# Layer 1's two convolutions with bf16 edge counts and three bf16 addends for each fp32 row

## Chip, cores and metric

The kernel runs on one core of one Trainium2 chip. The metric is the device time of a run in microseconds; runs of the kernel before took 3559.46 to 3566.12 us, with a median of 3564.37 us over 3 runs.

## What is computed

The reference is a chain of four graph layers over 3125 nodes of 256 features and 50000 edges that are sorted by their destination. After each layer the result is added to x and normalized. Only layer 1, a pair of graph convolutions, is computed otherwise by the change:

```python
def _gcn_conv(x, row, col, w, b, num_nodes):
    h = x @ w
    deg = jax.ops.segment_sum(jnp.ones_like(col, dtype=h.dtype), col, num_segments=num_nodes)
    dinv = jnp.where(deg > 0, jax.lax.rsqrt(deg), 0.0)
    norm = dinv[row] * dinv[col]
    msg = h[row] * norm[:, None]
    out = jax.ops.segment_sum(msg, col, num_segments=num_nodes)
    return out + b
...
h = _gcn_conv(x, row, col, w1, b1, num_nodes)      # 256 -> 300, row and col hold self loops too
h = jax.nn.relu(h)
out = _gcn_conv(h, row, col, w2, b2, num_nodes)    # 300 -> 256
...
x = _layernorm(x + _L0_gnn_ref(x, L0_gnn_weight, edge_weight1, src, dst, edge_type_16), axis=-1)
x = _layernorm(x + _L1_gnn_ref(x, edge_index, L1_gnn_w1, L1_gnn_b1, L1_gnn_w2, L1_gnn_b2), axis=-1)
```

## The kernel before

The program is a row of phases with a barrier of all engines between them: preparation, the transform by relation (`transform_by_relation`), layer 0's edges (`layer0_edges`), a norm, layer 1 (`layer1_convolutions`), a norm, and then layers 2 and 3.

Nodes are cut into NL = 25 blocks of P = 128. Layer 0's phase handles 98 groups of four edge tiles. In each group TensorE multiplies bf16 one-hot matrices of sources and destinations (`count`, the lines of group `l_counted`) and so gets, in PSUM, how many edges go from every source node to 16 destinations; that is done twice in a group, ScalarE copies each result into `counts` in SBUF as fp32 (`evacuate`, L787), and SyncE stores a full row of counts into the DRAM table `adjacency_table` (25 rows of 128 x 3200 numbers). Beside that, GpSimd gathers the edges' rows (L773), ScalarE scales them (L802), TensorE sums them and VectorE adds the sums to `acc` (L1008). The loop runs over 8 groups in one trip.

Layer 1 is then two products of the adjacency with a 3200 x 256 matrix. TensorE computes row n of the product (`conv`, L1155) as 25 matmuls, one for each source block b: the 128 x 128 block of counts is the stationary operand, and 256 fp32 columns of `acc` move through it. Rows 0 to 24 are the first convolution, rows 25 to 49 the second. They alternate between two PSUM banks, `summed`. In the first convolution the work on the row before stands between thirds of a row: `turn` (2 transposes, L1165), `hide` (6 fp32 matmuls of 128 columns, L1176), `bring_back` (3 of 256 columns, L1185). ScalarE takes the row out (`y`, L1124), and VectorE scales what comes back into the right operand of the second convolution (L1103). Ahead of all of it VectorE makes the 25 blocks of the first operand (L1095, one multiplication each) and then adds a bias to all of x in one instruction (L1100). In the second convolution VectorE adds each finished row into `acc` (L1109). SyncE reads each row of counts in five pieces, three rows ahead at most; a row waits for its bank (`y_set` or `out_set`) at its first block.

An fp32 matmul of the program stands as two MATMUL and two LDWEIGHTS records in the trace, a bf16 one as one of each.

## Time and profile before

| | |
|---|---|
| median of 3 runs | 3564.37 us (3559.46 to 3566.12) |
| the profiled execution | 3552.78 us, span 3551.3 us |
| TensorE, share of the span busy | 76% |
| VectorE, ScalarE, GpSimd | 47%, 26%, 34% |
| granted TensorE clock, mean | 0.827 of full speed |
| layer 1's convolutions | from about 1051 to 1670 us |

The busy shares are means over phases with different limits, so each phase has to be read by itself: first its place in the span, then what TensorE and the other engines do there.

### The profile page before, as it was taken

The page shows a single profiled execution, that of the slowest core. Times are in us where ns is not written, and L with a number is a line of the kernel's source. Part 1 is how long each engine was busy: PE and PEld are TensorE (multiplying, and loading weights), DVE is VectorE, ACT ScalarE, POOL GpSimd, SP SyncE. Part 2 cuts the span into 40 slices and gives each one's busy share as a digit, 9 for nine tenths or more (in the row PEclk, how much of TensorE's full clock was granted, in tenths as well). Part 3 has the DMA queues.
Part 4 walks back from the last instruction along what each step waited for, and adds up shares of the span by engine and source line. Part 5 has one row for each costly group of instructions (what it writes and reads, how often), then busy time and mean ns, then how long its engine had stood idle before and what let it go on. Part 6 is the DMA issues. An engine that isn't in the chain of part 4 may idle for free. (4 is left out here: it accounts for less than half of the span.)

```text
span 3551.3 us, 54356 instructions
## 1 busy us (share of the span) xinstructions
PE 2695.2 (76%) x11696; PEld 1462.8 (41%) x11697; DVE 1679.5 (47%) x4386; ACT 940.0 (26%) x1995; POOL 1222.5 (34%) x1194
## 2 busy tenths in 40 slices
PE   5999766666649999997869999989935983554440
PEld 2444211221128888886323333338833221222220
DVE  3444466666660000002138888851164766544437
ACT  1222245544421111000225555543311001111111
POOL 0000266666620000000137777730012502777760
PEclk9999866767669999999989999999977995555555
DMA  4343544444444333442368999950004643333331
GB/s 149 156 166 160 190 150 161 152 150 146 153 135 151 111 130 112 151 159 80 121 207 262 263 263 263 263 150 0 0 3 119 181 113 93 95 97 100 100 86 38
DMA packets 211694, 495.33 MB, mean 139 GB/s; under 512 B 52956, under 2 KB 92899, under 8 KB 204916
## 3 DMA queue, kind: packets, MB, share of 16 engines
q0 software_dynamic: 69056, 205.60, 19.8%
q1 hardware_dynamic: 131284, 225.38, 19.7%
q10 hardware_dynamic: 11104, 61.94, 4.3%
q14 instruction: 206, 1.69, 0.1%
q8 instruction: 44, 0.72, 0.1%
HBM read 373.05 MB, written 119.73 MB: 139 GB/s over the span
## 5 line engine op out<-in xcount | busy, mean ns | idle before, releaser
L1155 PE MATMUL l_summed<-acc,l_counts 128*128 128x256 f32 x2500 | 553.4, 380 | 33.1 <-DMA l_counts<-adjacency_table 33.1
L1155 PEld LDWEIGHTS l_summed<-acc,l_counts 128*128 128x128 f32 x2500 | 472.3, 190 | 96.1 <-DMA l_counts<-adjacency_table 33.5
L1396 POOL DMA_INDIRECT l2e_from_src<-message_src_table,src x392 | 376.7, 961 | 277.1 <-POOLq L1392 104.9
L773 POOL DMA_INDIRECT l_ring<-relation_table,src_type x392 | 384.7, 981 | 208.5 <-ACT l_rows L802 130.6
L1570 PE MATMUL l2e_edge_sum<-l2e_w_mix,l2e_mix 128*128 128x512 f32 x776 | 360.2, 607 | 26.5 <-DMA l2e_w_mix<-message_dst_table 26.5
L389 PE MATMUL rel_pair<-rel_weights,rel_x_t 128*128 128x512 f32 x832 | 359.8, 596 | 21.9 <-DMA rel_x_t<-in_x_t 21.9
L2255 POOL DMA_INDIRECT l3a_near_ring<-attention_table,src x196 | 211.5, 1079 | 330.7 <-PE l3a_bank L2415 179.6
L1405 ACT ACTIVATE l2e_hidden<-l2e_hidden 128x512 f32<-128x512 f32 x392 | 242.1, 630 | 250.1 <-DVE l2e_hidden L1476 248.3
L1476 DVE TENSOR_TENSOR l2e_hidden<-l2e_edge_sum,l2e_from_src 128x512 f32<-128x512 f32 x392 | 255.7, 686 | 9.5 <-PE l2e_edge_sum L1570 3.7
L389 PEld LDWEIGHTS rel_pair<-rel_weights,rel_x_t 128*128 128x128 f32 x832 | 158.9, 191 | 222.1 <-issue 222.1
L1267 POOL MEMSET acc<- 128x13312 f32 x1 | 11.2, 11192 | 684.8 <-POOLq L611 684.8
L1570 PEld LDWEIGHTS l2e_edge_sum<-l2e_w_mix,l2e_mix 128*128 128x128 f32 x776 | 140.2, 190 | 247.6 <-issue 148.9
L2255 POOL DMA_INDIRECT acc<-attention_table,src x168 | 187.5, 1116 | 51.2 <-issue 51.2
L2415 PE MATMUL l3a_bank<-l3a_slots,l3a_fold 128*128 128x264 f32 x196 | 121.6, 724 | 98.7 <-ACT l3a_slots L2302 50.7
L926 DVE TENSOR_SCALAR l_dst_hot<-iota_h,l_keys 128x400 bf16<-128x400 f16 x588 | 194.1, 330 | 0.0
L839 PE MATMUL l_counted<-l_dst_hot,l_src_hot 128*128 128x400 bf16 x196 | 91.4, 466 | 135.0 <-issue 99.9
L802 ACT ACTIVATE l_rows<-l_ring,weight 128x256 f32<-128x256 f32 x392 | 168.2, 496 | 30.1 <-DMA l_ring<-relation_table,src_type 30.0
L787 ACT ACTIVATE l_counts<-l_counted 128x400 f32<-128x400 f32 x196 | 98.4, 503 | 247.7 <-PE l_counted L852 246.6
L1103 DVE TENSOR_SCALAR acc<-l_back,dinv 128x256 f32<-128x256 f32 x25 | 12.1, 484 | 317.1 <-PE l_back L1185 317.1
L885 PE MATMUL l_total<-l_slots,l_fold 128*128 128x257 f32 x196 | 90.4, 552 | 79.1 <-ACT l_slots L794 51.1
L924 DVE TENSOR_SCALAR l_src_hot<-iota_h,l_keys 128x128 bf16<-128x128 f16 x588 | 149.0, 253 | 0.2 <-issue 0.2
L852 PE MATMUL l_counted<-l_dst_hot,l_src_hot 128*128 128x400 bf16 x392 | 144.9, 467 | 0.0
(373 smaller groups left out, 3617.0 us busy)
## 6 DMA issues: line engine op xcount, KB each, us to landing
l_counts<-adjacency_table SPq DMA_DIRECT2D x250, 320.0 KB, 5.1
relation_table<-acc ACTq DMA_DIRECT2D x26, 2048.0 KB, 6.4
adjacency_table<-l_counts SPq DMA_DIRECT2D x25, 1600.0 KB
l3a_row_bytes<-edge_byte_table SPq DMA_DIRECT2D x98, 192.0 KB, 3.4
l2e_dst_all<-dst_by_group_table SPq DMA_DIRECT2D x98, 128.0 KB
l2e_mix<-in_edge_attr_t SPq DMA_DIRECT2D x98, 128.0 KB
l2e_w_mix<-message_dst_table SPq DMA_DIRECT2D x98, 128.0 KB
message_src_table<-l2t_rows SPq DMA_DIRECT2D x26, 256.0 KB
```

The lines of the kernel that those rows point to most:

```text
L389: last = pe.matmul(banks[b][:], x_t[:, h, k, :], st.rel_weights[:, b, :, k, :], start=(k == 0), stop=(k == KC - 1))
L773: pool.indirect_dma_start(ring[:, t % RING, :], None, st.rel_rows, bass.IndirectOffsetOnAxis(ap=st.src_type[:, t:t + 1], axis=0)).then_inc ...
L802: act.activation(rows[:, k, 0:D], ring[:, k, :], ACT.Copy, scale=st.weight[:, bass.ds(g * GROUP + k % GROUP, 1)]).then_inc(scaled, 1)
L852: last = pe.matmul(bank[:, 0:COUNTS], src_hot[:, slot, v, :], dst_hot[:, slot, v, :], start=False, stop=(v == VISITS - 1))
L924: dve.tensor_scalar(src_hot[:, slot, v, :], st.iota_h[:, 0:P], keys[:, u % 2, h, 0, v:v + 1], None, ALU.is_equal)
L926: last = dve.tensor_scalar(dst_hot[:, slot, v, :], st.iota_h[:], keys[:, u % 2, h, 1, v:v + 1], None, ALU.is_equal)
L1155: last = pe.matmul(bank[:, 0:D], counts[:, n % KEPT, b, :], st.acc[:, of:of + D], start=(b == 0), stop=(b == NL - 1))
L1396: pool.indirect_dma_start(from_src[:, k, :], None, st.src_rows, bass.IndirectOffsetOnAxis(ap=st.src[:, t:t + 1], axis=0)).then_inc(src_in[ ...
L1405: act.activation(hidden[:, k, :], hidden[:, k, :], ACT.Relu).then_inc(relued, 1)
L1476: dve.tensor_tensor(hidden[:, k, :], edge_sum[k % GROUP][:], from_src[:, k, :], ALU.add).then_inc(all_added, 1)
L1570: pe.matmul(edge_sum[k][:], mix[:, h, k * P:(k + 1) * P], w_mix[:, h, :], start=True, stop=True).then_inc(attr_summed, 1)
L2255: pool.indirect_dma_start(rings[g % LAPS][:, t % GROUP, :], None, st.gat_rows, bass.IndirectOffsetOnAxis(ap=st.src[:, t:t + 1], axis=0)).t ...
```

## The change

Counts are stored as bf16, in a table of half the bytes; whole numbers up to 129 are kept exactly that way where the counts stay that small. Whether they do is decided on the chip: `crowded_nodes` compares the destinations of edges that are 128 apart, two more small matmuls sum that, and `flags` makes the number `heavy_i`. Each engine reads it in layer 0 and in layer 1 (`heavy_flag`, a load into a register) and branches: where it is 1, layer 0 writes an fp32 table too and layer 1 runs the program of before; where it is 0, layer 1 runs a new program. The branch stands in layer 0's loop on ScalarE, once for each evacuation, and on SyncE.

The new program of layer 1 cuts each fp32 operand row into three bf16 addends whose sum is the fp32 number: high, mid and low. A block of a row is then two bf16 matmuls with the same counts: 512 columns (high and mid) and 256 columns (low, onto the half of high). So a bank holds two halves, which are added when the row is taken out (`take_y` on ScalarE, then `add_y` on VectorE; two instructions on VectorE in the second convolution). VectorE and ScalarE take the operand apart: for each block of the first, three instructions on VectorE and two on ScalarE; for each of the second, five on VectorE. Rows 0 and 1 are computed together, block by block, and the work on row n-2 (not n-1) stands between the thirds of row n.

```diff
@@ layer0_edges
-        counts = sb("counts", [P, 2, NL, P])
+        counts, counts_f = sb("counts", [P, 2, NL, P], BF16), sb("counts_f", [P, 2, NL, P])
@@ evacuate (ScalarE)
                     place = FINE * (2 * (u % SLOT) + h)
+                    act.sem_inc(turn, 1)
+                    with act.If(heavy > 0):
+                        if u % SLOT == 0 and h == 0:
+                            act.wait_ge(heavy_stored[u // SLOT], 16 * it)
+                            act.sem_inc(turn, 1)
+                        act.activation(counts_f[:, u // SLOT, :, place:place + FINE],
+                                       counted[h][:, 0:COUNTS].rearrange("p (b d) -> p b d", b=NL), ACT.Copy).then_inc(heavy_set, 1)
@@ flags (VectorE)
                 link(dve.tensor_single_scalar(st.is_unsorted[:], banks[PAIRS - 1][:, 0:1], 1.0, ALU.min))
+                link(dve.tensor_single_scalar(st.is_heavy[:], banks[PAIRS - 1][0:1, 1:2], 1.0, ALU.min))
+                dve.tensor_copy(st.heavy_i[:], st.is_heavy[:])
@@ layer1_convolutions, VectorE
+            def take_first_apart():
+                for i in range(NL + 2):
+                    if i < NL:
+                        dve.tensor_scalar(whole[:, i % SCRATCH, :], st.x[:, D * i:D * (i + 1)], st.dinv[:, i:i + 1], None,
+                                          ALU.mult).then_inc(whole_set, 1)
+                    if 1 <= i <= NL:
+                        b = i - 1
+                        dve.wait_ge(high_set, b + 1)
+                        dve.tensor_tensor(rest[:, b % SCRATCH, :], whole[:, b % SCRATCH, :], first_parts[:, b, 0:D],
+                                          ALU.subtract).then_inc(rest_set, 1)
+                    if i >= 2:
+                        b = i - 2
+                        dve.wait_ge(mid_set, b + 1)
+                        dve.tensor_tensor(first_parts[:, b, 2 * D:PARTS], rest[:, b % SCRATCH, :], first_parts[:, b, D:2 * D],
+                                          ALU.subtract).then_inc(parts_set, 1)
+            def bf16_parts():
+                take_first_apart()
+                shift_x()
+                add_y(0)
+                add_y(1)
+                for w in range(NL):
+                    take_second_apart(w)
+                    if w + 2 < NL:
+                        add_y(w + 2)
@@ TensorE
+            def bf16_block(n, b):
+                bank, parts = summed[n % 2], (first_parts if n < NL else second_parts)[:, b, :]
+                if b % HALF == 0:
+                    pe.wait_ge(halves_in[n % SLOTS][b // HALF], 16 * (n // SLOTS + 1))
+                if n < 2:
+                    pe.wait_ge(parts_set, b + 1)
+                elif n == NL:
+                    pe.wait_ge(back_set, b + 1)
+                edges = few_counts[:, n % SLOTS, b, :]
+                if b < NL - 1:
+                    pe.matmul(bank[:, 0:2 * D], edges, parts[:, 0:2 * D], start=(b == 0), stop=False)
+                    pe.matmul(bank[:, 0:D], edges, parts[:, 2 * D:PARTS], start=False, stop=False)
+            def bf16_conv(n, low, high):
+                if low == 0 and 2 <= n < NL + 2:
+                    pe.wait_ge(y_set, n - 1)
+                elif low == 0 and n >= NL + 2:
+                    pe.wait_ge(out_set, n - NL - 1)
+                for b in range(low, high):
+                    bf16_block(n, b)
+            def bf16_program():
+                third = NL // 3
+                for b in range(NL):
+                    bf16_block(0, b)
+                    bf16_block(1, b)
+                for n in range(2, NL):
+                    bf16_conv(n, 0, third)
+                    turn(n - 2)
+                    bf16_conv(n, third, 2 * third)
+                    hide(n - 2)
+                    bf16_conv(n, 2 * third, NL)
+                    bring_back(n - 2, back_read)
+                bf16_conv(NL, 0, 6)
+                turn(NL - 2)
+                bf16_conv(NL, 6, 9)
+                hide(NL - 2)
+                turn(NL - 1)
+                bf16_conv(NL, 9, 14)
+                bring_back(NL - 2, back_read)
+                hide(NL - 1)
+                bf16_conv(NL, 14, 20)
+                bring_back(NL - 1, back_read)
+                bf16_conv(NL, 20, NL)
+                for n in range(NL + 1, 2 * NL):
+                    bf16_conv(n, 0, NL)
```

On TensorE, in the first convolution, the program before has these rows (one row of counts: 25 matmuls in three stretches, with the work on the row before between them):

```order
L1155 MATMUL l_summed<-acc,l_counts 128x256 x8
L1165 MATMUL l_turned<-ident,l_y 128x128 x2
L1155 MATMUL l_summed<-acc,l_counts 128x256 x8
L1176 MATMUL l_hidden<-l_y_t,l_w 100x128 x6
L1155 MATMUL l_summed<-acc,l_counts 128x256 x9
L1185 MATMUL l_back<-l_w,l_z_t 128x256 x3
```

The changed program has at the same place, around the first transposes (`l_few_counts` are the bf16 counts, and `acc` holds the three addends):

```order
L1353 MATMUL l_summed<-acc,l_few_counts 128x512
L1354 MATMUL l_summed<-acc,l_few_counts 128x256
L1319 MATMUL l_turned<-ident,l_y 128x128 x2
L1353 MATMUL l_summed<-acc,l_few_counts 128x512
L1354 MATMUL l_summed<-acc,l_few_counts 128x256
```

So one fp32 matmul has become two bf16 ones, and the transposes stand at the same third of a row, of a row one further back.

On VectorE, at the start of layer 1, before:

```order
L1092 RECIPROCAL dinv<-l_std 128x26
L1095 TENSOR_SCALAR acc<-x,dinv 128x256 x25
L1100 TENSOR_TENSOR x<-x,l_b 128x6656
L1103 TENSOR_SCALAR acc<-l_back,dinv 128x256 x25
```

And after (the three rows at the end repeat until all 25 blocks are taken apart; the instruction over x and the first sums `y` come behind them):

```order
L1165 RECIPROCAL dinv<-l_std 128x26
L1248 REGISTER_ALU
L1248 COMPARE_AND_BRANCH
L1176 TENSOR_SCALAR l_whole<-x,dinv 128x256 x2
L1181 TENSOR_TENSOR l_rest<-l_whole,acc 128x256
L1176 TENSOR_SCALAR l_whole<-x,dinv 128x256
L1181 TENSOR_TENSOR l_rest<-l_whole,acc 128x256
L1186 TENSOR_TENSOR acc<-l_rest,acc 128x256
```

Each block has one instruction before, and three now, of which two wait for ScalarE.

## Rows read from the trace of the kernel before

**Rows 1.** The page, costliest groups: busy us, mean ns, idle before

```profile
L1155 PE MATMUL l_summed<-acc,l_counts 128*128 128x256 f32 x2500 | 553.4, 380 | 33.1 <-DMA l_counts<-adjacency_table 33.1
L1155 PEld LDWEIGHTS l_summed<-acc,l_counts 128*128 128x128 f32 x2500 | 472.3, 190 | 96.1 <-DMA l_counts<-adjacency_table 33.5
L1176 PE MATMUL l_hidden<-l_y_t,l_w 128*100 128x128 f32 x300 | 36.9, 273 | 0.5 <-ACT l_y_t L1128 0.5
L1176 PEld LDWEIGHTS l_hidden<-l_y_t,l_w 128*100 128x100 f32 x300 | 35.6, 167 | 2.5 <-ACT l_y_t L1128 0.7
```

**Rows 2.** Windows of layer 1's second half: PE, PEld, DVE, ACT, POOL, clock, DMA

```profile
1410.00:1660.00 250.00, 250.00 (x1160) 220.09 (x1159) 11.62 (x24) 0.00 (x0) 0.00 (x0) 1.00 0.43 145
```

**Rows 3.** Timeline, one adjacency row of the first half to the next

```profile
1353.44 3.62 PE L1155 MATMUL l_summed<-acc,l_counts 128*128 128x256 f32 x16
...
1367.06 3.62 PE L1155 MATMUL l_summed<-acc,l_counts 128*128 128x256 f32 x16
```

**Rows 4.** Timeline, start of the convolutions: start us, us

```profile
1051.81 2.25 SPq L1077 DMA_DIRECT2D l_counts<-adjacency_table  x5
...
1052.79 6.66 DVE L1095 TENSOR_SCALAR acc<-x,dinv 128x256 f32<-128x256 f32 x25
...
1054.81 16.15 PE L1155 MATMUL l_summed<-acc,l_counts 128*128 128x256 f32 x66 [33.10 <-DMA l_counts<-adjacency_table]
...
1063.52 7.09 DVE L1100 TENSOR_TENSOR x<-x,l_b 128x6656 f32<-128x6656 f32 x1 [4.08 <-DMA l_b<-in_L_b]
...
1067.63 0.47 ACT L1124 ACTIVATE l_y<-l_summed,dinv 128x256 f32<-128x256 f32 x1 [15.23 <-PE l_summed L1155]
```

**Rows 5.** Window at the start: eighth value is the granted clock

```profile
1057.00:1058.00 1.00, 1.00 (x4) 0.73 (x4) 1.00 (x5) 0.00 (x0) 0.00 (x0) 0.50 1.03 386
```

**Rows 6.** One line of layer 0, bf16: ns min/median/max

```profile
L852 PEld LDWEIGHTS l_counted<-l_dst_hot,l_src_hot x392: 95/106/152, 417.2 to 1015.7; 128*128 128x128 bf16 x196
L852 PE MATMUL l_counted<-l_dst_hot,l_src_hot x392: 329/496/541, 417.3 to 1016.0; 128*128 128x400 bf16 x196
```

**Rows 7.** Groups by form: prices on VectorE

```profile
L1737 DVE TENSOR_TENSOR acc<-acc,x x26 | 11.0, 425 | 6.2 <-DVE acc L1734 6.2
...
L1103 DVE TENSOR_SCALAR acc<-l_back,dinv 128x256 f32<-128x256 f32 x25 | 12.1, 484 | 317.1 <-PE l_back L1185 317.1
```

**Rows 8.** Timeline, a group of layer 0

```profile
702.91 1.70 ACT L802 ACTIVATE l_rows<-l_ring,weight 128x256 f32<-128x256 f32 x4
...
704.49 0.83 PE L852 MATMUL l_counted<-l_dst_hot,l_src_hot 128*128 128x400 bf16 x2
...
705.01 0.49 DVE L1008 SCALAR_TENSOR_TENSOR acc<-l_total,l2g_this_window,acc 128x257 f32 x1 [0.37 <-issue]
...
705.36 0.50 ACT L787 ACTIVATE l_counts<-l_counted 128x400 f32<-128x400 f32 x1 [0.75 <-PE l_counted L852]
```

**Rows 9.** The branch behind L840, on TensorE's queue

```profile
L840 PEldq COMPARE_BRANCH  x196: 77/208/342, 416.8 to 1014.6; - x196
```

**Rows 10.** Timeline, end of layer 0 and start of its norm

```profile
1023.19 1.39 DVE L1035 MEMSET l_counts<- 128x1600 f32 x1 [0.28 <-issue]
...
1024.66 0.34 SPq L763 DMA_DIRECT2D adjacency_table<-l_counts  x1
...
1031.27 1.28 ACT L697 ACT_TABLE_LOAD   x1 [13.27 <-PEq L726]
```

**Rows 11.** Timeline, end of the convolutions and start of the norm

```profile
1669.08 0.48 DVE L1109 SCALAR_TENSOR_TENSOR acc<-l_summed,dinv,x 128x256 f32<-128x256 f32 x1 [10.31 <-PE l_summed L1155]
...
1670.98 8.59 DVE L656 BATCH_NORM_STATS2 ln_stats<-acc  x26 [1.41 <-PEq L1046]
```

**Rows 12.** Reads of the flag for layer 3

```profile
L1879 DVEq TENSOR_LOAD <-unsorted_i x1: 317/317/317, 2714.1 to 2714.1; - x1
```

**Rows 13.** Timeline, the phase that the flag skips

```profile
2711.76 0.21 DVE L1874 COPY highest_src<-logits 128x104 f32<-128x104 f32 x1
...
2718.78 0.22 DVE L2434 COPY l3a_at_node<-logits 128x104 f32<-128x104 f32 x1 [6.81 <-PEq L1887]
```

## The prediction on record

> **What bounds the kernel now.** I read the page's costliest groups first. The matmuls of L1155 lead it: 553 us of TensorE in 2500 records, 1250 fp32 matmuls [rows 1]. Then I read stretches of layer 1, because the page's shares average over phases. In the second half TensorE is busy for all of 250 us at full granted clock (1.00, which is 2.4 GHz), VectorE for 12 us, ScalarE not at all, and the DMA engines are used to 0.43 [rows 2]. So TensorE alone sets the end there: 250 us over 1160 records is 215.5 ns a record, 431 ns a block, 10.78 us a row of 25 blocks. In the first half a row starts 13.62 us after the one before [rows 3]; the 2.84 us above 10.78 are the transposes and small matmuls, which the change leaves in fp32. A column that moves through once at 2.4 GHz takes 0.417 ns; 215.5 ns is 256 columns twice (213.3 ns) and 2.2 ns.
>
> **A block.** The new block moves 512 and 256 columns once each: 213.3 + 106.7 + 2 x 2.2 = 324 ns, 8.11 us a row. That bf16 moves one column a cycle is shown in layer 0: two matmuls of 400 columns stand in 0.83 us where one takes about 0.50 [rows 6, 8], so the second starts 0.33 us after the first, which is 400 columns at 1.2 GHz. The open point is the weight loads. Their number stays 2500, but the slot shrinks from 215 ns to 107 ns for half of them. A bf16 load of 128 columns takes 95 to 152 ns, median 106 [rows 6]. Two rows say that the load's duration needn't fit the slot: fp32 loads of 190 ns lie behind 215 ns slots without cost, and for L1176 loads of 167 ns belong to matmuls that follow each other at 36.9 / 300 = 123 ns [rows 1]. I take them as hidden. Bounds: 0, and 2 x 106 = 212 ns a block if none of it is hidden.
>
> The Trainium skill (TensorE: Matmul & The Clock Gate, LDWEIGHTS) gives a load's time as its columns over 1.2 GHz, 107 ns here, exactly the slot of the 256-column matmul. The trace's median of 106 ns agrees with the figure; by it the load would just be covered and the sum would be the same, with no reserve.
>
> **The start.** Before, VectorE makes the operands at 6.66 / 25 = 0.27 us a block and TensorE runs from 1054.81 [rows 4]. Row 0 is taken out at 1067.63, so it took 12.8 instead of 10.8 us: the clock stood at 0.50 in the first microseconds [rows 4, 5], which cost 2 us. Now a block takes on VectorE 0.27 us and two subtractions, and on ScalarE two copies at 1.70 / 4 = 0.43 us [rows 8]. A subtraction of 256 numbers lasts 0.425 us [rows 7]; back to back, as L1100 does 6656 numbers in 7.09 us [rows 4], 256 take 0.27 us, and I add 0.06 for its start: 0.33. So VectorE needs 0.93 and ScalarE 0.86 us a block. I take 0.95 with the waits between them (bounds 0.86, where only the engines' throughput counts, and 1.3, where nothing overlaps on VectorE). The last addend is ready about 25 us after 1053, at 1078. TensorE needs 0.65 us for the two rows' blocks and waits for the addends; rows 0 and 1 end at about 1078.5.
>
> What is late next: `add_y(0)` stands on VectorE behind the instruction over x of 7.09 us [rows 4], which nothing hides now. Row 2 needs row 0's bank, so it waits for `y_set`: 1078 + 7.1 + 0.5 = 1085.7. TensorE has by then been idle for 7 us, and I charge another 2 us at the half clock: 1087.7. The load of the counts is shorter than this (0.8 MB a row, and 386 GB/s flow at the start [rows 5]).
>
> **The steady rows.** A row n of 2 to 24 takes 8.11 + 2.84 = 10.95 us, 23 of them 251.9: 1339.6. VectorE's chain for a row is one evacuation from PSUM (0.484 [rows 7]), four dependent instructions of up to 0.425, and `add_y`, 0.484: 2.7 us, some 3 with its waits, where 10.95 are there. ScalarE has five instructions as before.
>
> Row 25 holds the work on two rows, 8.11 + 2 x 2.84 = 13.8 us, and its last block waits for the last `take_second_apart`: `bring_back(24)` ends about 12.5 us into the row, 2.5 us of VectorE follow, so 15.4: 1355.0. Twenty-four rows of 8.11 then end at 1549.6. Two dependent evacuations on VectorE (0.484 each, with about 0.2 before) end at 1550.9. Before, this was 1669.08 + 0.48 = 1669.56 [rows 11]. Gain 118.7 us.
>
> **Around it.** The end of layer 1 now jumps over the fp32 program on every engine. A barrier without a jump takes 1.4 us [rows 11]; the phase that the other flag skips takes 7.0 us, with a DMA store ahead of it [rows 13]. The price is 0 to 5.6 us; I take 3, since TensorE jumps while VectorE finishes. A read of the flag takes 0.32 us [rows 12], once on the path: 0.3. The flag's making adds a small dependent instruction or two at the transform's end, 0.3 (0 to 1.3 if the comparison of all edges isn't hidden by TensorE).
>
> In layer 0 ScalarE gets a branch before each of 196 evacuations. A branch on TensorE's queue takes 77 to 342 ns, median 208 [rows 9]. In a plain group ScalarE idles 0.75 us before L787, and VectorE's L1008 waits for no result [rows 8]; this slack takes two branches, so I charge 2 us in all (0 to 12 in the likeliest case). The last store of counts halves: it is issued at 1024.66 after a 1.39 us memset, and the norm starts at 1031.27 [rows 10]; half the memset and some 2 us of transfer are saved, -2.5 (0 to -3.5).
>
> **The sum** against the profiled execution: -118.7 + 3 + 0.3 + 0.3 + 2 - 2.5 = -115.6, so 3552.8 becomes 3437.2. The median of the runs shown lies 11.6 us above this execution; with the same step it becomes 3448.8, and I say 3449.
>
> **Rivals.** (1) The branches lie on layer 0's path. Against it stands the slack above; for it, ScalarE stands between TensorE's sums and VectorE's additions in each group, and the loop's slowest groups have no reserve. 196 x 0.208 = 41 us, 67 at 0.342: time 3490 to 3515. 8%.
> (2) The other side: weight loads are not hidden at the short slots. With x ns a load the block costs 324 + 2x. The change has 107 ns a block of reserve, less 17 us of start and end (14 ns a block): it decides at 46 ns a load. With 106 ns it would be 1250 x 212 = 265 us worse than the sum, about 3714. For it: no row shows a 107 ns slot with bf16 loads at full clock. Against it: both fp32 groups above. 3% past the point, 4% for a part of it (say 20 ns a load, +50, 3499).
> (3) TensorE doesn't keep the full clock, or a wait appears in each steady row, for `y_set` or the halves of the counts. One microsecond a row gives 48 us, 3497. The DMA needs 0.8 MB in 8.1 us, less than before in bytes a microsecond. 3%.
> (4) The flag is 1, and the fp32 program runs. Then layer 1 stays as it is, and layer 0 gets 196 more evacuations of 0.50 us [rows 8]: 3567 to 3660. There are 16 edges for a node on average, so 1%.
> (5) Faster than forecast, under 3428: the addends come quicker and the jump is free. 3%.
>
> **How the numbers follow.** The likeliest case, 78%, reaches from 3430 to 3468 by its bounds: 0.86 to 1.3 us a block at the start (-2 to +9), the jump (-3 to +3), layer 0 (-2 to +10), the median's own spread (3 us either way). To leave out no more than 2 in 10 I go from 3428 to 3482. A change of 0.2% (7 us) is about what a measurement tells here. Faster 0.95, same 0.01, slower 0.04 (rivals 2 and 4).
>
> **What would show it.** In the changed trace: second-half rows 8.1 us apart (8.1 confirms the hidden loads, 10 or more refutes them); first-half rows 10.95 apart; TensorE idle some 7 us before row 2, released by ScalarE's or VectorE's `y`; the addends at 0.95 us a block; granted clock 1.00 from there; layer 0's phase no longer than 2 us more; a gap of about 4 us ahead of the norm's first instruction. The prediction is wrong if the row pitch is above 8.5 us, if layer 0's loop grows by over 15 us, or if a steady row waits.

## The result: 3408.35 us, and the profile after

The changed kernel took a median of 3408.35 us over 4 runs (3405.21 to 3412.21), where the kernel before took 3561.91 us beside it (3557.25 to 3566.12, 4 runs): a ratio of 0.9572 with a 95% interval of 0.9556 to 0.9588. The forecast was 3449 us, with a range of 3428 to 3482, so the sign was right and the gain larger than the range allowed. Measured again later, the same kernel took 3404.05 us (0.9581, 0.9566 to 0.9595).

The page of the changed kernel, its costliest groups and its issues of transfers, has these lines for layer 1 and for the stores of counts:

```profile
L1354 PE MATMUL l_summed<-acc,l_few_counts 128*128 128x256 bf16 x600 | 165.8, 276 | 40.4 <-DVE acc L1186 31.9
...
L1353 PE MATMUL l_summed<-l_counts,l_few_counts 128*128 128x512 bf16 x574 | 189.5, 379 | 0.0
...
L1354 PE MATMUL l_summed<-l_counts,l_few_counts 128*128 128x256 bf16 x600 | 163.6, 273 | 1.4
...
adjacency_table<-l_counts SPq DMA_DIRECT2D x25, 800.0 KB
```

The 2500 fp32 records of [rows 1] have become 600 of 512 columns and 600 of 256 in each half (of L1353 the trace lacks 33 records in the first half and 26 in the second; the last block of each row has two lines of its own), and a store has 800 KB, where before it had 1600.

Windows of the changed kernel, with the columns of [rows 2]: the start of layer 1 while operands are taken apart, four microseconds at the begin of row 2 and four a little later, the steady rows of the first half, and those of the second:

```profile
1031.00:1052.00 21.00, 18.40 (x93) 9.25 (x94) 20.85 (x68) 16.54 (x45) 0.00 (x0) 0.84 0.36 109
...
1060.00:1064.00 4.00, 4.00 (x14) 1.93 (x14) 0.00 (x0) 0.00 (x0) 0.00 (x0) 0.50 0.01 5
1065.00:1069.00 4.00, 4.00 (x31) 2.96 (x29) 0.00 (x0) 0.38 (x1) 0.00 (x0) 1.00 0.00 0
...
1064.00:1290.00 226.00, 224.54 (x1418) 155.94 (x1445) 46.38 (x120) 36.03 (x104) 0.00 (x0) 1.00 0.22 73
1330.00:1520.00 190.00, 188.74 (x1148) 114.28 (x1170) 22.36 (x47) 0.00 (x0) 0.00 (x0) 1.00 0.29 96
```

TensorE is still the one engine that is busy throughout (188.74 of 190 us, clock 1.00), as in [rows 2]. VectorE's timeline in the second half gives the row: two outputs 8.13 us apart, where a row of [rows 2] took 10.78.

```profile
1402.22 0.48 DVE L1222 SCALAR_TENSOR_TENSOR acc<-l_summed,dinv,x 128x256 f32<-128x256 f32 x1 [7.12 <-PE l_summed L1357]
...
1410.35 0.48 DVE L1222 SCALAR_TENSOR_TENSOR acc<-l_summed,dinv,x 128x256 f32<-128x256 f32 x1 [7.12 <-PE l_summed L1357]
```

The start of layer 1, after the last addend (answers to [rows 4]):

```profile
1051.09 0.99 DVE L1186 TENSOR_TENSOR acc<-l_rest,acc 128x256 bf16<-128x256 f32 x2
1051.99 7.09 DVE L1171 TENSOR_TENSOR x<-x,l_b 128x6656 f32<-128x6656 f32 x1
1058.99 0.87 DVE L1191 SCALAR_TENSOR_TENSOR l_y<-l_summed,dinv,l_y 128x256 f32<-128x256 f32 x2
...
1059.93 0.42 PE L1354 MATMUL l_summed<-acc,l_few_counts 128*128 128x256 bf16 x1 [6.90 <-DVE l_y L1191]
```

TensorE stands idle for 6.90 us and is released by `add_y`, which stood behind the instruction over x. The window from 1060 shows the clock that this cost: 0.50, the level of 1.2 GHz, and from 1065 again 1.00.

The end of layer 1, where every engine jumps over the fp32 program (answers to [rows 11]):

```profile
1524.10 0.48 DVE L1222 SCALAR_TENSOR_TENSOR acc<-l_summed,dinv,x 128x256 f32<-128x256 f32 x1 [7.12 <-PE l_summed L1357]
1524.62 0.48 DVE L1225 SCALAR_TENSOR_TENSOR acc<-l_summed,dinv,acc 128x256 f32<-128x256 f32 x1
1526.66 3.69 DVE L667 BATCH_NORM_STATS2 ln_stats<-acc  x11 [1.56 <-PEq L1089]
```

The end of layer 0 (answers to [rows 10]):

```profile
1000.26 0.72 DVE L1069 MEMSET l_counts<- 128x800 uint32 x1
1001.06 0.35 SPq L782 DMA_DIRECT2D adjacency_table<-l_counts  x1
1005.89 1.28 ACT L708 ACT_TABLE_LOAD   x1 [11.31 <-PEq L737]
```

**Where the time went, part by part.** Each part is read in the two profiled executions, 3551.3 and 3410.7 us of span.

```
part (from, to)                               before    after     difference  forecast
ahead of layer 0's loop (first l_fold)         417.00    417.94     +0.9       +0.3
layer 0's loop (first to last l_fold)          603.6     580.0     -23.6       +2
last l_fold to layer 1's first (in_edges)       31.2      29.1      -2.1       -2.5
layer 1 (in_edges to its last output)          617.7     498.1    -119.6     -118.4
all after it (jump, layers 2 and 3)           1881.7    1885.6      +3.9       +3
sum                                           3551.3    3410.7    -140.5     -115.6
```

`l_fold` is VectorE's instruction on the fold matrix (L968 before, L1002 after), one for each of the 98 groups; in_edges is the copy at 1051.86 and at 1026.97. The forecast's +0.3 for the flag's read is in layer 1's. Almost the whole difference to the sum stands in one line: 25.6 us in the loop of layer 0. The profile taken in the second measurement of the same kernel has 574.5 us for that loop and 498.0 for layer 1, and two kernels of the experiments below that leave layer 0 as it is have 570.5 (the instruction over x moved) and 583.2 (three matmuls a block). So the loop varies by some 13 us from one execution to another, still only half of the 25.6. Layer 1 takes 496.8 to 498.3 us in the eight profiles of kernels with the changed layer 1 untouched.

**Inside a trip of layer 0's loop.** From `l_fold` to `l_fold` the mean group of a trip takes, in us (12 trips, and 11 jumps back for the eighth):

```
group of the trip        1     2     3     4     5     6     7     8 (across the jump back)
before                 4.67  5.84  4.66  6.47  5.61  5.44  4.82  12.34
after                  4.69  5.72  4.83  5.90  5.71  5.38  4.96  10.68
```

Two groups changed: the eighth (1.66 x 11 = 18.3 us) and the fourth (0.58 x 12 = 7.0 us). In these two SyncE's stores of a full row of counts are issued. The timeline around one jump back shows it, of the kernel before and then of the changed one:

```profile
510.71 0.33 SPq L759 DMA_DIRECT2D adjacency_table<-l_counts  x1
...
516.14 0.10 PEld L839 LDWEIGHTS l_counted<-l_dst_hot,l_src_hot 128*128 128x128 bf16 x1 [4.12 <-issue]
...
521.57 0.29 DVE L968 TENSOR_TENSOR l_fold<-iota,l2g_slot_row 128x128 f32<-128x128 f32 x1 [7.32 <-issue]
```

```profile
510.28 0.34 SPq L773 DMA_DIRECT2D adjacency_table<-l_counts  x1
...
513.69 0.10 PEld L873 LDWEIGHTS l_counted<-l_dst_hot,l_src_hot 128*128 128x128 bf16 x1 [3.02 <-issue]
...
519.08 0.29 DVE L1002 TENSOR_TENSOR l_fold<-iota,l2g_slot_row 128x128 f32<-128x128 f32 x1 [5.95 <-issue]
```

TensorE goes on 5.43 us after the store's issue before and 3.41 us after; VectorE 10.86 and 8.80. "issue" names no releaser: the engine waits for nothing that the profile shows as work. What the profile does show is the DMA queues. Before, from 0.5 us behind the issue (511.21 to 516.71) and in the half microsecond that follows:

```profile
q1 hardware_dynamic: 144, 1.64, 81.0%
q0 software_dynamic: 125, 0.33, 15.5%
...
q0 software_dynamic: 57, 0.17, 94.7%
q14 instruction: 1, 0.01, 3.9%
```

And after, 510.78 to 514.28 and the half microsecond that follows:

```profile
q1 hardware_dynamic: 144, 0.82, 56.0%
q0 software_dynamic: 70, 0.22, 31.1%
...
q0 software_dynamic: 42, 0.12, 68.9%
q14 instruction: 1, 0.01, 4.9%
```

q1 is the store (144 packets, 1.64 or 0.82 MB), q0 are GpSimd's gathers, and q14 brings instructions. While these two stores' packets run, no packet of instructions is seen, and one comes behind them. Before, it is so at all 11 jumps back: the first packet comes 0.1 to 1.0 us behind the end of the store. After, it is so at ten of the 11 (0.1 to 1.9 us behind); at one a packet comes inside the store's time. The gathers pause too: of their 125 packets before, 24 lie in the first microsecond of the window and 101 in its last 1.5. On the mean of the 11 stores before they move 3 KB in a half microsecond from 1.5 to 4.5 us behind the issue, and after 4 to 5 KB from 2 to 3 us, where it is some 40 to 50 KB in the microsecond ahead of the issue. Packets of instructions, counted by half microseconds from each store's issue and added over the 11 stores:

```
                     0 to 3   3 to 3.5  3.5 to 4  4 to 4.5  4.5 to 5.5  5.5 to 6  6 to 6.5  6.5 to 7
before (q14)           0         0         0         0          0          1         9         1
after (q14)            0         1         3         6          2          0         2         5
```

The store's own packets end at 5.7 to 6.0 us behind the issue before, and at 3.0 to 4.2 after. The next `l_fold` stands on average 11.0 us behind the issue before and 9.0 after.

### The profile page after: what moved, and what is told of

Read it like the earlier page. It is cut to its first block and busy times, and to the rows that moved or that the text cites. A ratio compares the mean times of both kernels' runs of the same rounds, so it can differ in the third digit from the quotient of the medians.

```text
span 3410.7 us, 54868 instructions
## 1 busy us (share of the span) xinstructions
PE 2566.0 (75%) x11641; PEld 1234.7 (36%) x11701; DVE 1756.2 (51%) x4590; ACT 957.0 (28%) x2045; POOL 1227.3 (36%) x1194
## 5 line engine op out<-in xcount | busy, mean ns | idle before, releaser
L1354 PE MATMUL l_summed<-acc,l_few_counts 128*128 128x256 bf16 x600 | 165.8, 276 | 40.4 <-DVE acc L1186 31.9
L1353 PE MATMUL l_summed<-acc,l_few_counts 128*128 128x512 bf16 x567 | 194.0, 386 | 2.5 <-DMA l_few_counts<-adjacency_table 2.0
L1353 PE MATMUL l_summed<-l_counts,l_few_counts 128*128 128x512 bf16 x574 | 189.5, 379 | 0.0
L873 PE MATMUL l_counted<-l_dst_hot,l_src_hot 128*128 128x400 bf16 x196 | 91.8, 468 | 110.6 <-issue 67.3
L820 ACT ACTIVATE l_counts<-l_counted 128x400 bf16<-128x400 f32 x196 | 98.5, 503 | 250.5 <-PE l_counted L886 246.1
L1354 PE MATMUL l_summed<-l_counts,l_few_counts 128*128 128x256 bf16 x600 | 163.6, 273 | 1.4
```

The lines of the kernel that those rows point to most:

```text
L1353: pe.matmul(bank[:, 0:2 * D], edges, parts[:, 0:2 * D], start=(b == 0), stop=False)
L1354: pe.matmul(bank[:, 0:D], edges, parts[:, 2 * D:PARTS], start=False, stop=False)
```

## The experiments

The leading theory after the result, theory A in the expectations, is that layer 0 got shorter because each of the loop's stores has half the bytes, and that the store next to the jump back carries most of it. Its rival is that something else in the changed code does it: the new branches, the bf16 copies or where the code lies. Other runs test terms of layer 1. Each expectation stands as it was written before its run. A ratio is to the kernel before as measured beside the run, because that kernel itself had medians of 3561.91, 3556.51, 3557.79 and 3553.86 us on the four occasions; a time of one occasion less a time of another can be off by some 8 us. Where a run has no ratio, it was run once and its profile is read.

**Each store of the changed loop issued twice**, the second time into a table of its own, so that the loop stores the bytes of before (the waits for a store, not shown, then wait for both):

```diff
                                  counts[:, s, :, :].rearrange("p b d -> p (b d)")).then_inc(stored[s], 16)
+                    sp.dma_start(st.counts_again[bass.ds(2 * it + s, 1), :, :].rearrange("w p f -> p (w f)"),
+                                 counts[:, s, :, :].rearrange("p b d -> p (b d)")).then_inc(stored[s], 16)
```

> The changed kernel, with each of the 24 stores of counts in layer 0's loop issued twice (the copy goes to a table of its own, so a pair moves the 1.6 MB of the kernel before). Theory A (the smaller store is what made layer 0 24 us shorter, mostly because code for the jump back at the end of a trip, and other transfers, no longer stand behind 1.6 MB): the additions of layer 0, first to last, take 600 to 606 us instead of 580.0, the group across the jump back about 12.3 us instead of 10.7, the whole run 20 to 25 us longer than the changed kernel. Theory B (the new code on ScalarE and SyncE, its branches and other phase, did it): 578 to 583 us, no change.

It took 3440.05 us (3437.68 to 3442.11), 0.9674 (0.9658 to 0.969): 31.7 us more than the changed kernel, 25.5 by the two profiled executions, where 20 to 25 had been expected. Layer 0's loop took 606.7 us, and its groups 4.70, 5.80, 4.74, 6.55, 5.28, 5.56, 4.89 and 12.62 us, the pattern of before. The waits of layer 0's loop (430 to 990 us; total, times, longest) in the kernel before, in the changed one, and in this one:

```profile
DVE l_fold L968 <- issue: 117.7, 52, 8.2
...
PEld l_counted L839 <- issue: 97.9, 81, 4.7
```

```profile
DVE l_fold L1002 <- issue: 93.2, 56, 6.6
...
PEld l_counted L873 <- issue: 70.7, 88, 3.3
```

```profile
DVE l_fold L1006 <- issue: 122.7, 52, 8.1
```

VectorE's idle time for "issue" falls by 24.5 us with the change, about the 23.6 us of the loop, and comes back with the bytes. That the two are so close is partly chance: with the store moved in the kernel before (below) the same idle time is 105.4 us, less than the 117.7, and the loop is longer.

**The kernel before with half the bytes.** Of each row of counts 13 of 25 blocks are stored in the loop, and layer 1 reads the first ten blocks again in place of the rest, so its counts are others; nothing of the change is in it.

```diff
-                    sp.dma_start(st.counts[bass.ds(2 * it + s, 1), :, :].rearrange("w p f -> p (w f)"),
-                                 counts[:, s, :, :].rearrange("p b d -> p (b d)")).then_inc(stored[s], 16)
+                    sp.dma_start(st.counts[bass.ds(2 * it + s, 1), :, 0:P * 13].rearrange("w p f -> p (w f)"),
+                                 counts[:, s, 0:13, :].rearrange("p b d -> p (b d)")).then_inc(stored[s], 16)
...
-                                 st.counts[n % NL, :, PIECE * P * p:PIECE * P * (p + 1)]).then_inc(counts_in[n % KEPT][p], 16)
+                                 st.counts[n % NL, :, PIECE * P * (p % 2):PIECE * P * (p % 2 + 1)]).then_inc(counts_in[n % KEPT][p], 16)
```

> The kernel before, with 13 of the 25 blocks stored for each row of counts in the loop, 0.83 MB instead of 1.6 MB; layer 1 reads the same number of bytes as before, but from the first ten blocks alone, so layer 1's values are others (this part of the computation is changed). Nothing of the new code is in it. Theory A: layer 0 takes 580 to 584 us instead of 603.6, the run is 18 to 25 us shorter than before. Theory B: no change, within 3 us.

3525.46 us (3520.56 to 3530.52), 0.9911 (0.9894 to 0.9927), beside 3556.51 for the kernel before: -31.1 us, of which the loop explains 23.1; the two profiled spans are 25.5 apart. The loop took 580.5 us, its eighth group 10.88 and its fourth 5.85. So the gain of layer 0 comes without any new code, and the rival falls.

**The changed kernel without ScalarE's branches.** The 196 branches in `evacuate`, and what they guard, are left out:

```diff
-                    act.sem_inc(turn, 1)
-                    with act.If(heavy > 0):
-                        if u % SLOT == 0 and h == 0:
...
```

> The changed kernel without the branch ahead of each evacuation on ScalarE (the fp32 evacuation for a set flag is left out, the flag is 0 on this input). Theory A, and my first estimate for the branches (2 us in all): layer 0 within 3 us of 580.0, the run within 4 us of the changed kernel. Theory B: layer 0 goes back towards 604 us. A rival of the prediction (branches on the path at 0.2 us each): layer 0 becomes 20 to 40 us shorter, so that the store's gain was even larger.

3406.72 us (3405.63 to 3409.3), 0.958 (0.9564 to 0.9596); loop 576.4 us, where the changed kernel had 580.0 and 574.5 in its two profiles. In the trace of the changed kernel such a branch (L814, 196 times) takes 45 to 55 ns on ScalarE's queue. What 196 branches cost is within this scatter: at most a few microseconds. The branches on SyncE were left in.

**Which of the two stores.** Only the second store of a trip (`s` is 1, the one beside the jump back) is issued twice; in another kernel only the first, with `s in (0,)`:

```diff
+                    if s in (1,):
+                        sp.dma_start(st.counts_again[bass.ds(2 * it + s, 1), :, :].rearrange("w p f -> p (w f)"),
+                                     counts[:, s, :, :].rearrange("p b d -> p (b d)")).then_inc(stored[s], 16)
```

> The changed kernel with only the second store of each trip (the one issued just ahead of the jump back) issued twice. If the place beside the jump back is what counts (theory A): the group across the jump back takes 12.3 to 12.6 us as in the kernel before, the other groups stay as in the changed kernel, additions of layer 0 from first to last about 602 us. If a byte costs the same wherever it is moved (A2): about 593 us, half of the 26.7 us that both stores cost.

> The changed kernel with only the first store of each trip (issued in the middle of the trip) issued twice. Theory A: the jump back stays at 10.7 us, the fourth interval of a trip goes from 5.90 to about 6.5 us, and layer 0 takes 586 to 588 us. A2: about 593 us.

With the second store doubled the run took 3429.02 us; the eighth group went from 10.68 to 12.57 us and no other by more than 0.21; the loop took 599.6 us. With the first doubled it was 3414.85 us; the fourth group went from 5.90 to 6.58, the eighth stayed at 10.6, and the loop took 584.4. One profile's loop says little here (583.2 is found with nothing changed in layer 0), but the groups do: in the five profiles with the changed stores left alone the eighth takes 10.49 to 10.99 us and the fourth 5.66 to 5.90. So 0.8 MB more costs 1.9 us at each jump back and 0.7 us in the middle of the trip, and nothing that is seen elsewhere.

**The second store one group later.** If the store costs so much because it stands beside the jump back, it should cost less behind it.

```diff
-                    sp.wait_ge(evacuated, 2 * TURN * it + 2 * SLOT * (s + 1) + 2)
+                    sp.wait_ge(evacuated, 2 * TURN * it + 2 * SLOT * (s + 1) + 2 + (2 if s else 0))
```

> The changed kernel, with the second store of each trip issued after the first group of the next trip is evacuated, so past the jump back and its fetch of code. Theory A: the group across the jump back loses what the 0.8 MB still cost there, about as much as the first halving gave (1.7 us a trip): 9 us instead of 10.7, layer 0 about 560 us, the run 15 to 22 us shorter than the changed kernel. If only the bytes in all count, wherever the store stands (theory A2: less competition for the gathers): the store costs the same elsewhere, layer 0 within 4 us of 580.

3403.59 us (3397.37 to 3406.17), 0.9567 (0.9551 to 0.9583), loop 572.5 us: a miss. The eighth group fell to 9.76 us, by 0.92, and the first rose by 0.28; the 7 us that are left of this over 11 trips are within the scatter of the loop, and the run is no better than the changed kernel's second measurement. The expectation took the whole lengthening beside the jump back as the store's; it is 0.9 us for 0.8 MB.

**Two groups later, in the changed kernel and in the one before** (`+ (4 if s else 0)` in the same line):

> The changed kernel, with the second store of each trip issued after the second group of the next trip is evacuated. In the first try at a late store it was issued at 467.85 us of that run, while VectorE's wait at the jump back went on to 470.25, so it still stood ahead of part of VectorE's fetch. Theory A: now nothing of the store is beside the fetch; the group across the jump back takes 8.8 to 9.3 us (9.76 with the first try, 10.7 in the changed kernel), layer 0 565 us or less, if the store costs less beside ordinary groups. A2 (the bytes cost the same anywhere): layer 0 570 to 580 us.

> The kernel before with only that: the second fp32 store of each trip issued two groups later. Theory A: the group across the jump back falls from 12.3 to 9 to 9.5 us, as in the changed kernel with the same move, since the store's size no longer matters there; layer 0 falls from 603.6 to 565 to 580 us and the run gets 25 to 38 us shorter than before, more than the halved store gave (31 us). A2: no change in layer 0, within 5 us.

The changed kernel with it took 3410.74 us (3408.09 to 3416.22), 0.96 (0.9585 to 0.9615), with a loop of 579.5 us, where theory A had 565 or less and A2 570 to 580: the eighth group again 9.76, but the third rose from 4.83 to 5.85, so the 10 us won are given back. The kernel before with it took 3564.63 us (3560.51 to 3568.84), 1.0031 (1.002 to 1.0041), with a loop of 612.2 us: 0.3% slower, where theory A had expected a gain and A2 no change. Its groups took 4.56, 6.79, 6.06, 6.78, 6.12, 5.61, 4.68 and 10.00 us. The eighth fell by 2.34, the second and the third rose by 0.95 and 1.40, and the fourth and the fifth by 0.3 and 0.5. The timeline of this kernel around one moved store:

```profile
477.48 0.37 SPq L759 DMA_DIRECT2D adjacency_table<-l_counts  x1
...
478.95 0.96 POOL L773 DMA_INDIRECT l_ring<-relation_table,src_type  x1 [3.10 <-ACT l_rows L802]
...
482.17 0.29 DVE L968 TENSOR_TENSOR l_fold<-iota,l2g_slot_row 128x128 f32<-128x128 f32 x1 [2.00 <-issue]
482.22 0.10 PEld L839 LDWEIGHTS l_counted<-l_dst_hot,l_src_hot 128*128 128x128 bf16 x1 [3.66 <-issue]
```

The "issue" waits, 3.66 us on TensorE and 2.00 on VectorE, now stand 4.7 us behind the store's new place. Theory A's narrower form, that only the place beside the jump back makes the store dear, falls: two groups later it costs as much or more. But the place is not without effect either: 0.8 MB more cost 1.9 us beside the jump and 0.7 us in the middle of a trip. Fewer bytes helped at both places of a store.

The runs with the store moved are also the control for the packets of instructions at the jump back: they show when these come with no store there. Read from the traces, mean of the 11 jumps back, in us from the `l_fold` of group 8:

```
                                   store there    last packet   next l_fold behind
                                                  (q14)         that packet
before                             1.6 MB         10.24         2.10
changed, second store twice        2 x 0.8 MB     10.49         2.08
before, 13 of 25 blocks stored     0.83 MB         8.73         2.14
changed                            0.8 MB          8.60         2.09
before, store two groups later     none            7.83         2.17
changed, store two groups later    none            7.66         2.10
```

The last packet comes later with more bytes beside it, and VectorE's next `l_fold` follows it by 2.1 us, whatever the program and the store. So at the jump back the bytes reach VectorE by way of the packets of instructions, and neither the gathers nor the new code have to be called on. The first packet needs 4.4 to 6.8 us from that `l_fold` even with no store, so most of the silence during a store of 0.8 MB would be there without it.

**The instruction over x behind row 2's operands.** The prediction named it as what is late next.

```diff
                 take_first_apart()
-                shift_x()
                 add_y(0)
                 add_y(1)
                 for w in range(NL):
                     take_second_apart(w)
                     if w + 2 < NL:
                         add_y(w + 2)
+                    if w == 0:
+                        shift_x()
```

> The changed kernel with the one instruction over all of x (7.09 us on VectorE) moved from ahead of the first sums y to behind the first block of the second operand. The prediction's step: TensorE's 6.9 us of waiting before row 2 go, and with them the cold start behind them (2 us): layer 1 is 8.5 to 9.5 us shorter, since VectorE has 8 us free in a row of 10.95. Rival: VectorE is then late for row 2's or 3's bank or for the last addends, and the wait only moves: less than 3 us gained.

3399.54 us (3395.61 to 3402.89), 0.9555 (0.9539 to 0.9571). Layer 1 took 489.8 us (1017.2 to 1507.0) in place of 498.1: -8.3, close to the 8.5 to 9.5 expected, and the rival falls. VectorE's timeline:

```profile
1057.18 0.48 DVE L1191 SCALAR_TENSOR_TENSOR l_y<-l_summed,dinv,l_y 128x256 f32<-128x256 f32 x1
1057.57 7.08 DVE L1171 TENSOR_TENSOR x<-x,l_b 128x6656 f32<-128x6656 f32 x1
1066.15 0.48 DVE L1198 TENSOR_SCALAR l_whole<-l_back,dinv 128x256 f32<-128x256 f32 x1 [1.50 <-PE l_back L1340]
```

The 7.08 us now end 1.50 us before VectorE is wanted again, so they are hidden. Together with the store two groups later it took 3403.86 us (3396.93 to 3410.32), 0.9573 (0.9557 to 0.9589), and layer 1 again 489.8 us. The 3385 to 3395 us expected for it were missed, since the moved store wins nothing (loop 584.1 us):

> The changed kernel with both moves: the second store of a trip two groups later, and the instruction over all of x behind the first block of the second operand. Layer 1 8.5 to 9.5 us shorter than the changed kernel as measured with the second move alone, layer 0 as in the run with the first move alone: 3385 to 3395 us, ratio to the kernel before about 0.952. Rival: one of the gains doesn't add, 3400 us.

So of all kernels run, the one with this edit alone is the best measured; its interval overlaps those of the changed kernel, but the 8.3 us of layer 1 are clear of the 1.5 us by which layer 1 varies.

**Three matmuls a block.** The 512 columns are cut into two of 256, with 1200 more loads of weights, so that nearly every load stands in a slot of 107 ns.

```diff
-                    pe.matmul(bank[:, 0:2 * D], edges, parts[:, 0:2 * D], start=(b == 0), stop=False)
+                    pe.matmul(bank[:, 0:D], edges, parts[:, 0:D], start=(b == 0), stop=False)
+                    pe.matmul(bank[:, D:2 * D], edges, parts[:, D:2 * D], start=False, stop=False)
```

> The changed kernel with the 512-column matmul of each block (all blocks but the last of a row) cut into two of 256 columns with the same counts: 1200 more matmuls and 1200 more weight loads, all in slots of 107 ns. If loads are hidden in a slot of 107 ns too (the prediction's step): 2.2 ns more a block, a row of the second half 8.18 us instead of 8.12, the run 2.6 us longer. If a load in such a slot costs what it lasts beyond hiding (rival 2): 20 to 100 ns a block, rows of 8.6 to 10.6 us, the run 25 to 120 us longer.

3418.24 us in its one run; layer 1 took 499.8 us, 1.7 more than the 498.1, where 2.6 had been expected. The rest of the difference to the changed kernel lies outside layer 1. Its groups in the second half (1330 to 1520 us) and two rows of its timeline:

```profile
L1353 PE MATMUL l_summed<-l_counts,l_few_counts 128*128 128x256 bf16 x554 | 151.0, 273 | 0.0
...
L1353 PEld LDWEIGHTS l_summed<-l_counts,l_few_counts 128*128 128x128 bf16 x554 | 54.2, 98 | 6.3
```

```profile
1406.74 0.48 DVE L1222 SCALAR_TENSOR_TENSOR acc<-l_summed,dinv,x 128x256 f32<-128x256 f32 x1 [7.18 <-PE l_summed L1358]
...
1414.93 0.48 DVE L1222 SCALAR_TENSOR_TENSOR acc<-l_summed,dinv,x 128x256 f32<-128x256 f32 x1 [7.18 <-PE l_summed L1358]
```

A row takes 8.19 us, 0.06 more than 8.13: 2.5 ns for each of its 24 extra matmuls. With three 98 ns loads in 325 ns nothing more is paid, so the loads are hidden.

**The changed kernel again**, as a measure of what a single profile can tell:

> The changed kernel as it is, for a second profile beside these: it tells how much layer 0 differs between executions of one kernel. I expect 575 to 585 us from the first addition to the last, and 3405 to 3412 us. If it is outside 573 to 587, differences of less than 8 us in layer 0 between single profiles mean nothing.

3404.05 us (3402.59 to 3409.07), 0.9581 (0.9566 to 0.9595); loop 574.5 us, layer 1 498.0. With the 570.5 and 583.2 us of the two kernels above, a loop's time from a single profile can't tell differences of less than some 13 us; the means of single groups can.

## Why the prediction was right in direction and too small in size

- **What bounds layer 1: right.** In the second half TensorE alone, at full clock, before and after; a block of 324 ns and rows of 8.11 us were forecast, 8.125 us measured (24 rows from 1329.1 to 1524.1). The weight loads are hidden, as taken; the run with three matmuls shows it for slots of 107 ns one after another. The Trainium skill (TensorE: Matmul & The Clock Gate, LDWEIGHTS) gives a load's time as its columns over 1.2 GHz, from which 107 ns is the estimate for 128 columns; the trace has 98, and the measurement decides.
- **The start of layer 1: right.** 0.95 us a block forecast, 0.91 measured (the 25 last addends, L1186, start from 1029.88 to 1051.65). Row 2 began 33.0 us behind in_edges, forecast 33.8. TensorE's idle time before it was 6.90 us (7 forecast), and seven blocks at 0.64 us in place of 0.325 (L1354 from 1059.93 to 1064.41) cost 2.2 us at the half clock (2 forecast). Moving the instruction over x won 8.3 of these 9.1 us, so the two costs were real and avoidable.
- **Steady rows of the first half: right.** 10.95 us forecast and measured. Layer 1 in all: -118.4 forecast with the flag's read, -119.6 measured.
- **The jump over the fp32 program: 3 us forecast, 0.15 measured.** The idle time before the norm is 1.56 us, where it was 1.41 [rows 11]. All eleven profiles of kernels with the changed layer 1 show 1.56 to 1.60 us. The row that gave the upper bound, [rows 13], was a phase with a store ahead of it, as the prediction said; whether the store made it long, no run shows. The other 3.7 us of that line of the table arise in layers 2 and 3, whose code the change leaves alone. They are not plain scatter: from layer 1's last output to the end these eleven profiles take 1882.7 to 1887.1 us, the three of the kernel before and its variants 1879.1 to 1882.7. On the mean the changed kernels are 2 us quicker up to layer 3 and lose 5.6 us in it. Why is open. So the 3 us of this line were about right in size, by luck: they were forecast for the jump, and arise elsewhere.
- **The last store: right.** From the memset to the norm's table load 8.08 us [rows 10] became 5.63: -2.45 forecast as -2.5.
- **The branches: no contradiction.** 2 us were charged, which is within the scatter measured. The price that the rival took, 208 ns from TensorE's queue [rows 9], doesn't hold for ScalarE's, where a branch takes 45 ns.
- **The step that failed is layer 0's term in the sum.** The prediction priced there the branches and said "The last store of counts halves"; the other 24 stores, which halve too, stand in its sum nowhere, as if hidden. They are not. 25.6 us are missing there: -23.6 in place of +2. The runs show it from both sides: the bytes put back return the loop to 606.7 us (603.6 before), the bytes halved without the change make it 580.5. With this term alone put right the forecast would have been 3423 us, and 3408.35 within a range as wide as the one given. The rows for it were at hand: the loop's stores move 1600 KB each, VectorE idles 117.7 us for "issue" in the loop, and the costliest such waits stand behind a store. The prediction asked of each transfer how long it takes, and not what comes later because of it in the same DMA engines.
- **The median.** The prediction set the median 11.6 us above the profiled execution, as in the kernel before. For the changed kernel it lies 3.9 us below (3408.35 against 3412.21). Of the 40.5 us between 3448.8 and 3408.35, 25.0 are the sum (140.6 measured against 115.6) and 15.5 this step. It took the scatter of executions for a property of the kernel: the profiled execution before was faster than all four runs beside the result, that of the changed kernel the slowest of its four.
- **The rivals.** Branches on the path, loads not hidden, a lost clock or a wait in each row, and the flag at 1 (each row of counts is stored once, with 800 KB) are each refuted by a row above. The fifth, faster than forecast, came true, but in the main for another reason than the two that it gave: the addends were only 1 us quicker in all, and the jump was free, but its 2.85 us came back in layer 3.

How a store makes the engines wait is shown this far: at the jump back the packets of instructions come later with more bytes beside them, and VectorE goes on 2.1 us behind the last of them. Which engine's instructions a packet brings, and why TensorE goes on a little before a packet is seen (516.14 against one between 516.71 and 517.21), the trace doesn't tell. A store elsewhere works in another way: ahead of the `l_fold` that ends group 4 in the kernel before, VectorE idles 0.8 to 1.8 us for "issue", but in six of 12 trips no packet of instructions came in the 7 us before it, and with the store moved two groups later the last packet lies mostly 5 us back. What is waited for there, the gathers perhaps, no run shows. These points stay open.

## What to carry to other kernels

List every transfer that an edit makes smaller or larger, those inside loops first, and look at what else needs the DMA engines while each one runs: here 24 halved stores of 1.6 MB, which none of the engines waits for in the traces, were worth as much as a fifth of layer 1's own gain. Where idle time reads "issue" behind a loop's jump back, look at the queue of instruction packets: here that idle time ended 2.1 us behind such a packet, and a large transfer beside it made it longer. Moving the transfer two groups on only moved the cost; fewer bytes lowered it. Don't carry the distance between one profiled execution and a median over to another kernel: here this step alone was worth 15 us.

## What the runs showed of the hardware that was not expected

- A store of 1.6 MB in a loop lengthens the group across the jump back by 2.3 us (12.34 us with it, 10.00 in the same kernel with the store elsewhere), one of 0.8 MB by 0.9 us (10.68 and 9.76), though no engine waits for it. The first packet of instructions comes mostly 6 to 6.5 us behind the store's issue with 1.6 MB and mostly 3.5 to 4.5 us with 0.8 MB.
- The first instruction of VectorE's next group comes 2.1 us behind the last packet of instructions at the jump back (2.04 to 2.39 us at each jump of the six runs in the table).
- A jump over a whole program, taken by the four engines that have one at the end of layer 1, cost VectorE 0.15 us more than a barrier without it.
- The branch around the evacuation that is left out takes 45 ns on ScalarE's queue (L814), where one on TensorE's takes 208 ns [rows 9].
- A bf16 load of 128 columns takes 98 ns behind a matmul of 107 ns, over and over, at no cost but the 2.5 ns of one more matmul.
